# Norm products two units behind the squares, squares written to other memory, and routing steps moved, in an attention and mixture-of-experts kernel

### Which function is being tuned?

```python
def attn(x, w_qkv, w_out, decay_param):          # H = 16 heads
    q, k, v = split(x @ w_qkv)
    q, k = elu(q) + 1, elu(k) + 1
    running_kv = decay_scan(k * v, sigmoid(decay_param))
    running_ksum = decay_scan(k, sigmoid(decay_param))
    den = clip(sum(q * running_ksum, per_head), 1e-6)
    return (q * running_kv / den) @ w_out

def ffn(x, gate_w, w_gate, w_up, w_down, sw_gate, sw_up, sw_down):   # E = 8, K = 2, H = 352, shared H = 704
    scores = softmax(x @ gate_w)
    topk_w, topk_idx = top_k(scores, 2)
    comb = scatter(topk_w, topk_idx)
    g = silu(einsum('td,edh->teh', x, w_gate)) * einsum('td,edh->teh', x, w_up)
    routed = einsum('teh,ehd,te->td', g, w_down, comb)
    shared = silu(x @ sw_gate) * (x @ sw_up) @ sw_down
    return routed + shared

x = x + attn(layernorm(x), ...)
x = x + ffn(layernorm(x), ...)
```

### What does the change do?

The norm product of a piece, and the maximum over it, come two units behind its square, where they came one behind. Squares of the up and down pieces (16 of 24), of which only the row sum is read, are written to the memory that later holds gathered rows (`x_job`, read under the name `unread`), and no longer wait for a norm product; those of the gate pieces wait for the product three pieces before. In a down unit the norm product stays where it was, and the last two products of the router's logits move ahead to the first chunk of the second half. In the first block of the shared expert, steps 3 and 5 of the gate product write to the bank `ps_rt`, where all went to `ps_g`. The split of experts 4 to 7 comes one unit later; ranks are computed in unit 6 instead of 5, and VectorE's routing steps are regrouped. GpSimd issues gathers 1 to 3 ahead of the additions of the last two shared results, where these alternated. In the first block, some row operations change places with steps of the shared expert.

```diff
+        unread = x_job[:, :, :].rearrange("p b n -> p (b n)").bitcast(BF16)
...
-        RANK_UNIT = 5
+        RANK_UNIT = 6
...
-        TWICE = 4
-        split_unit = lambda e: SPLIT_UNIT + 3 * e - (e >= TWICE)
+        NORM_LAG = 2
+        split_unit = lambda e: SPLIT_UNIT + 3 * e
...
         def gate_bank(h):
-            return ps_g if h < STEPS or h % STEPS % 2 == 0 else ps_gate
+            if h < STEPS:
+                return ps_rt if h in (3, 5) else ps_g
+            return ps_g if h % STEPS % 2 == 0 else ps_gate
...
-                if 0 < h <= STEPS:
+                if h in (1, 2):
                     pe.wait_ge(s["silu_s"], h)
-                elif h > STEPS:
+                elif h > 3:
                     pe.wait_ge(s["silu_s"], h - 1)
+                elif h == 3:
+                    pe.wait_ge(s["x2_s"], last + 3)
...
-                        if b == 1 and c == FC and between is not None:
+                        if b == 1 and c == 0:
+                            first()
+                        if b == 1 and c == FC:
                             between()
...
-                def beside():
+                def last_logits():
                     if u == 3:
                         gate(last + 2)
                         gate(last + 3)
-                    if norm_unit(u - 1) is not None:
-                        column_norms(norm_unit(u - 1))
+
+                def beside():
+                    if norm_unit(u - NORM_LAG) is not None:
+                        column_norms(norm_unit(u - NORM_LAG))
...
-            for r in range(AHEAD):
+            gather(0)
+            add_shared(NT - 3)
+            for r in range(1, AHEAD):
                 gather(r)
-                if r < AHEAD - 1:
-                    add_shared(NT - AHEAD + 1 + r)
+            add_shared(NT - 2)
+            add_shared(NT - 1)
...
-                if m:
+                to = squares[:, 0:w.shape[1]]
+                if m > SHARED_PIECES and by_columns(m):
+                    act.wait_ge(s["norm_mm"], m - 2)
+                elif m and m <= SHARED_PIECES:
                     act.wait_ge(s["norm_mm"], m)
+                elif m:
+                    act.wait_ge(s["square_s"], m)
+                    to = unread[:, 0:w.shape[1]]
                 if not by_columns(m):
-                    act.activation(squares[:, 0:w.shape[1]], w, ACT.Square, accum_out=row_sum[:, m:m + 1])\
+                    act.activation(to, w, ACT.Square, accum_out=row_sum[:, m:m + 1])\
                         .then_inc(s["square_s"], 1)
...
-            rows_2(last)
             shared_silu(2)
             shared_upper(1)
+            rows_2(last)
...
-            residual(t + 5)
             shared_hidden(1)
             shared_rest(0)
+            residual(t + 5)
+            shared_rest(1)
             lo_2(t + 4)
             residual(t + 6)
-            shared_rest(1)
...
-            routing = {2: softmax_in, 3: lambda: (softmax_out(), best_two()), 4: lambda: (best_experts(), picks()),
-                       RANK_UNIT: first_slots, 6: slots, 7: places, 8: lambda: experts(job_ef, whole_no, jobs_end),
+            routing = {2: softmax_in, 3: lambda: (softmax_out(), best_two(), best_experts()), 4: picks,
+                       RANK_UNIT: first_slots, 7: lambda: (slots(), places()),
+                       8: lambda: experts(job_ef, whole_no, jobs_end),
...
-                if norm_unit(u - 1) is not None:
-                    column_max(norm_unit(u - 1))
+                if norm_unit(u - NORM_LAG) is not None:
+                    column_max(norm_unit(u - NORM_LAG))
```

More of the change, by code:

```diff
@@ L333, in preln_decay_attention_moe @@
         SPLIT_UNIT = NORM_UNIT + 5
-        TWICE = 4
-        split_unit = lambda e: SPLIT_UNIT + 3 * e - (e >= TWICE)
-        assert split_unit(E) <= HALVES * NT - 1
+        NORM_LAG = 2
+        split_unit = lambda e: SPLIT_UNIT + 3 * e
+        assert split_unit(E) <= HALVES * NT and NORM_UNIT + 2 + NORM_LAG <= SPLIT_UNIT - 1
         norm_unit = lambda u: SHARED_PIECES + u - NORM_UNIT if NORM_UNIT <= u < NORM_UNIT + 3 * E else None
@@ L719, in shared_up, with shared_down @@
                 shared_product(up_bank(h), h, 1).then_inc(s["u_mm"], 1)
-            def shared_down(n, between=None):
+            def shared_down(n, first, between):
                 def w(j, c, rows=slice(0, P)):
@@ L881, in _ @@
                 if p == 3:
-                    shared_down(n, beside)
+                    shared_down(n, last_logits, beside)
                     continue
@@ L1862, in _ @@
             shared_rest(2)
+            shared_hidden(3)
             lo_2(t + 7)
-            shared_hidden(3)
             shared_rest(3)
```

### Where does the old version spend its time?

How to read it: one execution, slowest core, us unless ns; L and a number is a source line. 1 busy time by engine, 2 the same in 40 slices (tenths; PEclk the granted TensorE clock), 3 DMA queues, 4 the chain that set the end, 5 groups by cost and what they waited for, 6 DMA issues and landing times.

```text
span 685.2 us, 12577 instructions
## 1 busy us (share of the span) xinstructions
PE 624.4 (91%) x4281; PEld 427.2 (62%) x4282; DVE 420.1 (61%) x831; ACT 267.0 (39%) x443; POOL 191.5 (28%) x250
## 2 busy tenths in 40 slices
PE   8999999999999979787886988999999999999992
PEld 7777677677777747464573755846555556556651
DVE  5998887988998645755766667634234224323421
ACT  4463643643533454355655657421111111111110
POOL 5210320330112324001120211224444544354432
PEclk9999999999999999999999999999999999999997
DMA  7740124414517775665445622348968869969933
GB/s 239 284 139 32 31 64 122 108 52 112 129 45 237 185 171 145 161 178 151 121 96 158 166 51 51 67 91 137 132 116 122 136 98 156 121 97 149 132 69 45
DMA packets 107141, 83.85 MB, mean 122 GB/s; under 512 B 77040, under 2 KB 83184, under 8 KB 107088
## 3 DMA queue, kind: packets, MB, share of 16 engines
q1 hardware_dynamic: 85744, 43.28, 27.2%
q0 software_dynamic: 12128, 26.88, 23.2%
q10 hardware_dynamic: 9216, 12.98, 5.6%
HBM read 43.80 MB, written 22.54 MB: 97 GB/s over the span
## 4 chain that ended last, share of the span: by engine, by line
PE 36%; DMA 14%; issue 10%; DVE 9%; ACT 4%; POOL 3%; ACTq 1%; POOLq 0%; SPq 0%; DVEq 0%
DMA x_in<-x_job 10%; PE ring L472 8%; PE ps_g L628 5%; PE ps_u L628 5%; PE ps_y L628 5%; PE ps_y L737 3%; PE ps_u L691 2%; DMA x_job<-xn_scratch,job_tok 2%; DVE ps_u L1644 2%; DVE routed L1717 2%; PE ps_g L691 2%; ACTq L454 1%; PE turn_h L671 1%; PE ps_gate L691 1%; ACT routed L1326 1%
## 5 line engine op out<-in xcount | busy, mean ns | idle before, releaser
L472 PE MATMUL ring<-xnT_h,wq_h 128*128 128x512 f32 x188 | 76.7, 408 | 2.7 <-DVE wq_l L1524 1.4
L472 PE MATMUL ring<-xnT_h,wq_l 128*128 128x512 f32 x188 | 74.3, 395 | 0.0
L472 PE MATMUL ring<-xnT_l,wq_h 128*128 128x512 f32 x188 | 74.1, 394 | 0.0
L1365 ACT CAST work<-turn_h 128x384 f16<-128x384 f32 x36 | 17.2, 479 | 142.6 <-PE turn_h L671 142.6
L628 PE MATMUL ps_g<-routed,x_in 128*128 x384 | 67.7, 313 | 5.0 <-DMA x_in<-x_job 5.0
L628 PE MATMUL ps_y<-routed,work 128*128 x288 | 67.4, 379 | 1.3 <-DVE work L1654 1.3
L1661 DVE SCALAR_TENSOR_TENSOR work<-ps_u,job_hid,work 128x352 f32<-128x352 f32 x36 | 21.0, 584 | 72.3 <-PE ps_u L628 44.5
L1199 POOL DMA_INDIRECT out_dram<-work,job_tok x32 | 52.0, 1624 | 44.7 <-DVE work L2054 19.9
L628 PE MATMUL ps_u<-routed,x_in 128*128 x384 | 62.5, 313 | 0.0
L1176 POOL DMA_DIRECT2D out_dram<-work x16 | 14.2, 888 | 167.8 <-ACT work L1372 167.5
L737 PE MATMUL ps_y<-shared,work 128*128 128x512 f16 x240 | 57.8, 395 | 3.0 <-DVE work L1649 3.0
(11 more groups left out here) (309 smaller groups left out, 1246.6 us busy)
## 6 DMA issues: line engine op xcount, KB each, us to landing
x_res<-in_L_attn_x_dram SPq DMA_DIRECT2D x20, 256.0 KB, 3.3
routed<-in_L_ffn_w_gate_dram ACTq DMA_DIRECT2D x6, 704.0 KB, 4.4
routed<-in_L_ffn_w_up_dram ACTq DMA_DIRECT2D x6, 704.0 KB, 5.8
out_dram<-x SPq DMA_DIRECT2D x16, 256.0 KB, 3.5
xn_scratch<-xn_hl SPq DMA_DIRECT2D x16, 256.0 KB, 2.5
out_dram<-work POOLq DMA_DIRECT2D x16, 256.0 KB, 4.1
x_in<-in_L_attn_x_dram SPq DMA_DIRECT2D x12, 256.0 KB, 3.1
routed<-in_L_ffn_w_down_dram ACTq DMA_DIRECT2D x6, 512.0 KB, 6.9
```

The costliest lines, as they stand in the source:

```text
L472: ins = pe.matmul(ps, a, b, start=(i == 0), stop=(i == len(steps) - 1))
L1365: act.copy(hidT[:, 0], turn_h[:, 0:FC, :]).then_inc(s["hidTh_s"], 1)
```

### How long did it take before?

| | before |
|---|---|
| median of 3 runs | 684.63 us (683.62 to 693.65) |
| the profiled execution, its own time | 686.96 us |
| its span | 685.2 us |
| TensorE busy over the span | 624.4 us (91%) |
| VectorE busy | 420.1 us (61%) |
| ScalarE busy | 267.0 us (39%) |
| TensorE busy, 248 to 452 us (most of the shared expert) | 174.81 of 204 us |
| VectorE busy in that stretch | 131.11 us |
| ScalarE busy in that stretch | 110.54 us |
| granted TensorE clock in that stretch | 0.97 of full speed |

### What happened to the run time?

Faster: a run takes 3.4% less time than it did.

The changed kernel takes 664.56 us (median of 4, 662.86 to 665.52); the kernel before 686.95 us (median of 4, 683.62 to 693.65). The ratio is 0.9659, 95% interval 0.9576 to 0.9742: faster by 3.4%. The forecast was 674 us, so the gain is about twice the one that was forecast; the time lies at the fast edge of the range that went with it (664 to 682 us). A second measurement gave 665.58 us and a ratio of 0.9685 (0.9622 to 0.9749).

A forecast was written before the change was run, and what follows sets the result against it. The prediction took TensorE to bound the shared expert's stretch, its in-order queue standing 22.7 us before norm products. From 684.6 us it took 9 for norm waits and 2 for gate bank and gathers: 673.6, predicted as 674 us, range 664 to 682.

The forecast's parts named there:

- the norm waits would go nearly whole: Shared expert: TensorE's 22.7 us of waits before norm products, longest 3.4 us, should go nearly whole with one unit more distance.
- the silu and low-part chains would take 60% of it back: Shared expert: 40% of 22.7 us, about 9 us, is won; the rest turns into waits for silu and low parts.
- two waits of one block: Shared expert, two units: 1.05 us for the cast is not won, as silu comes late; most of 2.30 us for the fold is.
- 2 us for the second gate bank and the earlier gathers: Gate bank takes perhaps 1 of 3.1 us of silu waits; gathers most of a routed job's 1.8 us; 2 us for both.
- The slower way: Silu chain takes all 22.7 us back; last two additions, behind three gathers, hold first routed results about 4 us: near 688 us.

### Why was the prediction wrong: the mechanism held, its size did not?

The main cause is that TensorE, whose queue is worked in order, no longer stands in front of the norm products. In the kernel before it stood 22.7 us there in thirteen places, in the changed kernel not at all. With the norm products put two units behind on the kernel before, and nothing else of the change but what that needs, the time fell from 685.14 to 673.15 us (ratio 0.9835, interval 0.9772 to 0.9899). With them put back to one unit in the changed kernel the time was 682.25 us (0.9953), where the changed kernel has 664.56 and 665.58 us (0.966 and 0.969) in two measurements: beside the rest of the change, that one step is worth about 17 us.

- *That the norm waits would go nearly whole*: held. No row of a wait on `turn_h` is left.
- *That the silu and low-part chains would take 60% of it back, so that only 9 of 22.7 us are won*: this is the step that failed, the term of the sum that was sized too small. In blocks 1 to 7 the waits for silu and low parts rose from 4.3 to 11.1 us in the first trace of the changed kernel and to 13.6 us in the second, by 6.8 or 9.3 us; 15.9 or 13.4 of the 22.7 us were won, 70% or 59%. First the three rows before, then the third of them after (the other two are 4.3 us each), then the three in the second trace:

```profile
PE ps_y L737 <- DVE work L1649: 3.0, 3, 2.3
PE ps_g L691 <- ACT work L1351: 1.1, 3, 0.4
PE ps_u L691 <- DVE work L1649: 0.2, 1, 0.2
...
PE ps_u L694 <- DVE work L1668: 2.5, 5, 1.1
...
PE ps_u L694 <- DVE work L1668: 5.0, 6, 2.2
PE ps_y L744 <- DVE work L1668: 4.4, 3, 1.9
PE ps_g L694 <- ACT work L1370: 4.2, 3, 2.0
```

The prediction read two waits of one block closely and got both right (1.05 us of norm wait became 1.20 us for the silu, nothing won; 2.30 us became 0.37 us for a low part). It then set 40% for all thirteen, less than these two give (most of 2.30 out of 3.35 us), and for this share it gave no working. Place by place, of the twelve waits in blocks 2 to 7, those of 1.06, 1.43, 1.15 and 1.05 us came back whole (1.70, 1.95, 1.14 and 1.20 us in the first trace) and the one of 3.08 us as 1.80 us. The other seven, 3.40, 2.30, 2.11, 1.82, 1.62, 1.55 and 0.62 us, 13.4 us together, left less than 0.4 us each. Two of them before, the places of 3.40 and 3.08 us, and the last of these after:

```profile
315.24 0.18 PE L483 MATMUL turn_h<-row_sum_h,ones_h 128*128 128x1 bf16 x1 [3.40 <-DVE row_sum_h L1677]
365.20 0.18 PE L483 MATMUL turn_h<-row_sum_h,ones_h 128*128 128x1 bf16 x1 [3.08 <-DVE row_sum_h L1677]
...
355.26 2.76 PE L744 MATMUL ps_y<-shared,work 128*128 128x512 f16 x12 [1.80 <-DVE work L1668]
```

This size rests on the traces. The time with the norm part alone gives 11.3 us, with an interval of 6.9 to 15.6 us, and would by itself leave room for 9.

- *No term for TensorE's clock*: missing. The kernel before had three stretches of 3 to 4 us in blocks 1 to 5 at a granted clock of 0.50, 1.2 GHz of 2.4, each behind idle time: after 3.40 us in front of a norm product, after 3.08 and 2.11 us in front of two, and after 1.54 us in front of one and 2.31 us for a low part. The same products in blocks 1 to 7 took 167.1 us of busy time before and 163.4 us after, 3.7 us less, with one such stretch left, behind a new wait of 2.3 us for turned (transposed) rows. In the second trace of the changed kernel they took 165.5 us, 1.6 us less, with two such stretches, behind waits of 1.95 us for a silu and 2.20 us for a low part. The Trainium skill, "TensorE: Matmul & The Clock Gate", section "What's actually happening", says that the engine has a half and a full rate and that recent activity decides between them; the two levels, 0.50 and 1.00, agree. How much of the time this is worth alone was not isolated: with three of the waits filled by idle products the clock stayed at 1.00 in two of the stretches, but half clock came up elsewhere and the time did not change (ratio 1.0003, 0.9964 to 1.0043).
- *Together*: in blocks 1 to 7 of the first trace, 22.7 us of norm waits go, 6.8 come back for silu and low parts and 2.3 for turned rows, 1.8 of other waits (ranks, issue) go, and 3.7 of busy time go: 19.1 us, against 18.0 us of these blocks in the timelines (195.1 to 177.1), the difference being small gaps that no row of a wait names.
- *2 us for the second gate bank and the earlier gathers*: not resolved. The first block fell by 1.3 us, from 43.7 to 42.4, but in other traces it took 42.6 and 42.8 us with one bank and 41.3 to 44.5 us with two. The third routed job waits 1.8 us for its rows before and not after, and 1.92 us with the gathers alone put back; yet the time of that kernel, 667.68 us, ratio 0.9728 (0.9628 to 0.9827), cannot be told from that of the changed one.
- *Nothing counted for the routing*: it moves more than was thought, and little of that is seen in the time. It shortens block 1 from about 31 to 27 us, because a chain of 16 small operations on VectorE, 3.9 us long, no longer stands ahead of the hidden rows that the down products wait for (with the routing put back, TensorE waits 4.46 us there), and it lengthens block 2, which took 26.8 us with the routing put back and 28.8 and 30.5 us in the changed kernel. Put back alone it left 667.11 us against 665.58, with overlapping intervals.
- *The slower way*, a silu chain that takes all 22.7 us back and additions that hold up the first routed results: neither showed; the routed part took 232.1 and 229.7 us after 233.4.

What stays open: the norm part alone (0.9835) and all the rest without it (0.9953) multiply to 0.979, where the whole is 0.966 and 0.969. Intervals of this width leave room for a few us that come only together, or for none; putting back the routing or the gathers singly found no step that carries them. In the lengths of blocks 1 to 7 nothing comes only together: from 195.1 us the norm part alone takes 15.1 off and the rest alone 4.2, both together 18.0 and 15.3 in two traces. So the size of the whole gain is not explained to better than a few us.

The Trainium skill, "Perfetto Trace Analysis", section "Optimization Strategy", advises to look on the engine one works for at the gaps and at the semaphores that end them, and to make those dependencies start sooner or complete faster. Here the trace agrees with it as a way to find the cost (22.7 us on two rows); the change did neither, and asked for the result later.

### What carries over to other kernels?

On an engine that takes its work in order, a small side product that waits holds up everything behind it; if its result is wanted only later, issue it a step later, and give the producers memory so that they don't wait for it in turn. To size such a move, go through the waits one by one and ask what the next instruction would wait for: here 30 to 41% of it came back, and two waits of one block were no sample. Count busy time as well as idle time where stalls are followed by a lower granted clock.

### What did the runs show of the hardware?

- Idle time of about 2.3 us on TensorE was followed by half clock in one execution and by full clock in another at the same place: behind the wait for the same fold the kernel before ran on at 1.00, and the kernel with three filled waits at 0.50 for about 3 us. Whether the filling brought this about is not shown: between 254 and 434 us, two traces of the changed kernel, one and the same program, have one stretch at half clock and two.
- Waits for gathered rows in the routed part differ between two traces of the same kernel: 3.8 us in one row in the first trace of the changed kernel, 1.0 us in the second, with 232.1 and 229.7 us for the whole part.
